# Four graph layers on eight cores: value weights loaded second, value bias added by TensorE, all orders planned anew

## The chip, the cores and the metric

The kernel runs on the eight cores of one Trainium2 chip. Each core works on 8 of the 64 graphs and talks to no other core. The metric is the device time in microseconds (us) of the slowest core.

## The reference

`x` is (64, 128, 256), `adj` is (64, 128, 128). Four residual layers follow one another, each on a normalised input:

```python
h = jnp.maximum(_layernorm(x, axis=-1), 0.0)
x = x + _L0_gnn_ref(h, adj, ...)   # adj * exp(q k^T), rows normalised, times value
h = jnp.maximum(_layernorm(x, axis=-1), 0.0)
x = x + _L1_gnn_ref(h, adj, ...)   # attention matrix used for two hops, relu
h = jnp.maximum(_layernorm(x, axis=-1), 0.0)
x = x + _L2_gnn_ref(h, adj, ...)   # masked softmax over axis 1, elu
h = jnp.maximum(_layernorm(x, axis=-1), 0.0)
x = x + _L3_gnn_ref(h, adj, ...)   # one softmax weight per node, times value
```

The change touches layer 0:

```python
query = jnp.einsum('bnd,od->bno', x, Wq_w) + Wq_b
keyt = jnp.einsum('bnd,od->bno', x, Wk_w) + Wk_b
value = jnp.einsum('bnd,od->bno', x, Wv_w) + Wv_b
weight = adj * jnp.exp(jnp.einsum('bqd,bkd->bqk', query, keyt))
weight = weight / jnp.sum(weight, axis=2, keepdims=True)
return jnp.einsum('bqk,bkd->bqd', weight, value)
```

Each row of `weight` sums to one, so the value bias can be added to every row of `value` or, once, to the result.

## The kernel before, in words

A core holds its 8 graphs as 4 pairs `p`, each with two halves `j`. Node rows lie on the 128 partitions. Nothing is looped: each engine has a straight list of steps, written by a planner. A step is a small function `do_name(p, j)`, its waits are `wait_ge` lines ahead of it, and the tables of `*_BANK` at the head of the file say which bank of PSUM each product uses. The two halves of a product, or two steps of different pairs, share an engine only by this written order; an engine never passes a step that waits.

Exact float32 products are made of float32r ones: an operand is split into an upper part (`h_hi`, `w_hi`) by ScalarE and a rest (`h_lo`, `w_lo`) by VectorE or GpSimd, and `accumulate` (line 68) adds hi·hi, hi·lo and lo·hi over the two halves of the features. So `do_keyq_hi` is 8 matmuls and `do_keyq_lo` 4, of 256 columns; `do_val0_hi` is 4 and `do_val0_lo` 2, of 258 columns.

Layer 0 runs like this for a pair: statistics (`do_stat0`, `do_aggr0`, VectorE), `do_negmean0`, `do_mom0`, `do_rstd0` (GpSimd), normalising half 0 on VectorE (`do_norm0_0`) and half 1 on GpSimd (`do_norm0_1`), transposes on TensorE (`do_turn0`), `do_hi0`, `do_lo0`, `do_h0`; then `do_keyq_*`, `do_val0_*`, `do_score0`, exponential (`do_exp0`), mask on GpSimd (`do_att0`), split (`do_att0_up`, `do_att0_rest`), `do_mix0`, and `do_x1` on VectorE, which writes the new `x`. Statistics of layer 1 follow (`do_stat1`, ..., `do_norm1`, `do_turn1`).

The key and query weights are first multiplied with each other by TensorE (`do_key_query_weights`, 8 matmuls on the two halves of `w_setup`), and split by `do_upper_kq` and `do_lower_kq`; the value weights come straight from HBM (`do_load_w0`, 257 KB) and are split by `do_upper_v0` and `do_lower_v0`. The other weights are split later (`do_lower_hop2`, `do_lower_hop10` on VectorE, `do_lower_vqk`, `do_lower_wh` on GpSimd). Three rows of biases for the hops are split on 32 partitions at a time (`do_hop_bias_upper`, `_copy`, `_lower`).

The value bias: TensorE spreads the bias column over all partitions (`do_value_rows`), VectorE subtracts one from it (`do_value_bias`; the one belongs to the elu of layer 2), and GpSimd adds it to the whole `x` of a pair, once the pair is normalised:

```python
def do_xb(p):
    last = pool.tensor_tensor(x[:, p], x[:, p], value_bias[:, 0:1, :].broadcast_to([P, G, D]), ALU.add)
```

All loads are issued by SyncE (SP) on one queue, in this order: x(0), the two halves of the setup weights, x(1), value weights, adjT(0), x(2), x(3), adjT(1), hop biases, and the rest. `do_warm_up` issues matmuls of 512 columns whose result nobody reads.

## Time and profile before

| | us |
|---|---|
| time, median of 3 runs (lowest to highest) | 101.21 (100.36 to 101.41) |
| the profiled execution, its own time | 99.97 |
| its span, slowest core (core 3) | 98.2 |
| spans of all cores | 96.0 to 98.2 |
| TensorE busy on core 3 | 91.3 (93%) |
| VectorE, ScalarE, GpSimd busy on core 3 | 66.1, 60.2, 48.4 |

The span goes from a core's first to its last instruction; the profiled execution took 1.77 us more than the longest span, for what lies around it. Busy time of TensorE counts overlapping matmuls up to their modelled ends, so where TensorE waits is better read from the start times of one matmul after another. "PE" is TensorE, "PEld" its weight load, "DVE" VectorE, "ACT" ScalarE, "POOL" GpSimd, "SPq" the queue of SyncE.

### The profile page before, as it was taken

Reading aid. Unit: us, or ns where it says so; the run is one execution under the profiler, and the core shown is the slowest. Engines: PE = TensorE matmul, PEld = TensorE weight load, DVE = VectorE, ACT = ScalarE, POOL = GpSimd, SP = SyncE. Lnnn points to the kernel's source line nnn. Section 1 sums busy time; section 2 is a strip of 40 time slices with the busy share of each in tenths; the row PEclk is TensorE's granted clock in tenths of the full one; section 3 lists DMA queues with packets and bytes.
Section 4 is the critical chain, followed back from the end, with each engine's and each line's share of the span. In section 5 each row is a group of like instructions: output and inputs, shape, how many; then the busy total and the mean of one; then the engine's idle time right before and its main releaser. Section 6 shows DMA issues by size and latency. Waiting matters only on the chain.

```text
span 98.2 us, 1815 instructions; the slowest of 8 cores (96.0 to 98.2 us)
## 1 busy us (share of the span) xinstructions
PE 91.3 (93%) x605; PEld 83.9 (85%) x605; DVE 66.1 (67%) x239; ACT 60.2 (61%) x187; POOL 48.4 (49%) x92
## 2 busy tenths in 40 slices
PE   3999889999999999999999999999999999989930
PEld 3788779999999899898899998988899898978920
DVE  2323695587996783958565771295969698898960
ACT  5000623469992674745418968579999999855500
POOL 3164259738999956377653254202352742712400
PEclk9999975589999999999999999999999999999995
DMA  2979999820000000000000000000000000030044
GB/s 40 290 158 296 238 274 326 271 104 0 0 0 0 3 10 0 0 0 0 0 0 0 7 0 0 0 0 0 0 7 0 3 0 0 0 103 7 7 149 171
DMA packets 4294, 6.05 MB, mean 62 GB/s; under 512 B 438, under 2 KB 2748, under 8 KB 4284
## 3 DMA queue, kind: packets, MB, share of 16 engines
q1 hardware_dynamic: 4284, 5.92, 21.6%
q8 instruction: 5, 0.08, 0.4%
q14 instruction: 5, 0.04, 0.1%
HBM read 4.87 MB, written 1.05 MB: 60 GB/s over the span
## 4 chain that ended last, share of the span: by engine, by line
PE 58%; POOL 10%; DVE 9%; ACT 9%; DMA 7%; SPq 2%; issue 1%; ACTq 0%
PE psum L68 33%; DMA w_all<-weights_in 7%; PE psum L1097 6%; PE psum L1212 2%; PE psum L1151 2%; PE psum L1197 2%; POOL w_lo L494 2%; PE psum L1162 2%; DVE y L1827 2%; POOL att_rest L443 2%; DVE x L1794 2%; PE psum L1273 2%; PE psum L1228 2%; PE psum L1157 1%; POOL x L436 1%
## 5 line engine op out<-in xcount | busy, mean ns | idle before, releaser
L68 PE MATMUL psum<-w_hi,h_hi 128*128 128x258 f32 (+4 forms) x84 | 27.3, 339 | 0.1
L68 PE MATMUL psum<-w_lo,h_hi 128*128 128x258 f32 (+4 forms) x84 | 25.6, 318 | 0.0
L68 PE MATMUL psum<-w_hi,h_lo 128*128 128x258 f32 (+4 forms) x84 | 20.0, 325 | 0.0
L68 PEld LDWEIGHTS psum<-w_hi,h_hi 128*128 128x128 f32 x84 | 16.4, 196 | 1.1 <-DVE x L1790 0.2
L68 PEld LDWEIGHTS psum<-w_lo,h_hi 128*128 128x128 f32 x84 | 16.5, 196 | 0.5
L68 PEld LDWEIGHTS psum<-w_hi,h_lo 128*128 128x128 f32 x84 | 13.5, 197 | 0.3 <-DVE h_lo L1774 0.2
L1103 PE MATMUL psum<-ones_r 128*128 128x512 f32 x19 | 7.6, 557 | 1.6 <-DVE val_upper L1659 1.6
L1103 PEld LDWEIGHTS psum<-ones_r 128*128 128x128 f32 x19 | 5.3, 286 | 2.7 <-DVE val_upper L1659 1.6
L436 POOL TENSOR_TENSOR x<-x,value_bias 128x512 f32<-128x512 f32 x4 | 5.1, 1276 | 3.0 <-DVE value_bias L1694 2.2
L483 POOL TENSOR_SCALAR leaky<-leaky,suminv 128x128 f32<-128x128 f32 x8 | 2.9, 370 | 6.3 <-DVE suminv L1786 6.1
L654 ACT ACTIVATE w_hi<-w_all 128x514 fp32r<-128x514 f32 x1 | 0.6, 634 | 7.8 <-DMA w_all<-weights_in 7.8
L463 POOL TENSOR_SCALAR alpha<-alpha,rowinv 128x128 f32<-128x128 f32 x8 | 2.9, 369 | 4.6 <-DVE rowinv L1749 4.4
L439 POOL TENSOR_TENSOR att<-att,adjT 128x256 f32<-128x256 f32 x4 | 3.1, 781 | 3.8 <-ACT att L678 3.8
L1740 DVE TENSOR_TENSOR hop_rest<-psum,hop_upper 128x512 fp32r<-128x512 f32 x4 | 2.8, 690 | 3.3 <-ACT hop_cols L690 3.3
L1151 PE MATMUL psum<-h,keyq_sb 128*128 128x128 f32 x32 | 4.9, 291 | 0.0
L1761 DVE SCALAR_TENSOR_TENSOR x<-psum,x 128x256 f32<-128x256 f32 x8 | 3.4, 419 | 2.2 <-PE psum L1097 2.2
L479 POOL TENSOR_TENSOR rstd<-squares,minus_half 128x2 f32<-128x2 f32 x4 | 2.8, 696 | 4.2 <-ACT y L725 4.2
L1757 DVE TENSOR_TENSOR hop_rest<-psum,hop_upper 128x512 fp32r<-128x512 f32 x4 | 2.7, 687 | 3.0 <-ACT hop_upper L709 3.0
L1097 PE MATMUL psum<-hop_upper,transT_upper 128*128 128x256 f32 x16 | 4.8, 297 | 0.0
L68 PE MATMUL psum<-h_hi,w_hi 128*128 128x256 f32 x16 | 4.3, 300 | 0.5 <-DVE w_lo L1667 0.5
L1698 DVE BATCH_NORM_STATS2 stats<-x 128x6 f32<-128x256 f32 x8 | 3.0, 415 | 2.5 <-DMA x<-x_in 2.5
L471 POOL TENSOR_TENSOR rstd<-squares,minus_half 128x2 f32<-128x2 f32 x4 | 2.8, 701 | 3.6 <-ACT y L717 3.6
(187 smaller groups left out, 280.4 us busy)
## 6 DMA issues: line engine op xcount, KB each, us to landing
x<-x_in SPq DMA_DIRECT2D x4, 256.0 KB, 6.2
y_out<-y SPq DMA_DIRECT2D x8, 128.0 KB, 2.0
w_all<-weights_in SPq DMA_DIRECT2D x1, 770.0 KB, 9.5
w_all<-weights_in SPq DMA_DIRECT2D x1, 642.0 KB, 10.3
w_setup<-setup_in SPq DMA_DIRECT2D x2, 262.5 KB, 4.3
adjT<-adjT_in SPq DMA_DIRECT2D x4, 128.0 KB, 8.3
w_turned<-turned_in SPq DMA_DIRECT2D x2, 256.0 KB, 8.3
adj<-adj_in SPq DMA_DIRECT2D x4, 128.0 KB, 9.5
```

The source lines that it names most:

```text
L68: last = pe.matmul(out, a, b, start=(start and n == 0), stop=(stop and n == len(steps) - 1), skip_group_check=seeded)
L436: last = pool.tensor_tensor(x[:, p], x[:, p], value_bias[:, 0:1, :].broadcast_to([P, G, D]), ALU.add)
L439: last = pool.tensor_tensor(att0[:, p], att0[:, p], adjT[:, p], ALU.mult)
L463: last = pool.tensor_scalar(alpha[:, p, j], alpha[:, p, j], rowinv1[:, p, j:j + 1], 1.0, ALU.mult, ALU.mult)
L471: last = pool.tensor_tensor(rstd2[:, p], squares2[:, p], minus_half[:, :], ALU.pow)
L479: last = pool.tensor_tensor(rstd3[:, p], squares3[:, p], minus_half[:, :], ALU.pow)
L483: last = pool.tensor_scalar(att2[:, p, j], att2[:, p, j], suminv2[:, p, j:j + 1], 1.0, ALU.mult, ALU.mult)
L1097: last = pe.matmul(out, a[:, p, j], b[:, p, j], start=False, stop=(a is transT_rest), skip_group_check=True)
L1103: last = pe.matmul(warm[:, :], ones_r[:, :], ones_r[:, 0:1].broadcast_to([P, 2 * D]), start=True, stop=True)
L1151: last = pe.matmul(score0(p)[:, j], keyq_sb[:, p, c, N * j:N * (j + 1)], h0[:, p, c, N * j:N * (j + 1)], start=(c == 0), stop=(c == C - 1))
L1698: last = vec.bn_stats(stats0[:, p, j], x[:, p, j])
L1761: last = vec.scalar_tensor_tensor(x[:, p, j], hop10(p)[:, j, D:2 * D], 0.0, x[:, p, j], ALU.max, ALU.add, accum_out=total2[:, p, j:j + 1])
```

## The change: what it does

1. `do_load_w0` is issued second, right behind x(0), ahead of the setup weights and x(1).
2. The value bias goes into the value product. `value_rows` is a tile of 128 partitions x 258, zero but for row 0 (upper part of the bias row, written by ScalarE) and row 32 (its rest, written by VectorE from a copy that ScalarE rounds). One more matmul in each `do_val0_hi`, with the all-ones tile as weights, adds the sum of these rows to all 128 rows of the product. `do_xb`, the four additions on GpSimd, is gone.
3. The order of steps on all engines, the waits that follow from it, and the tables of banks are planned anew, from landings of the loads that were measured, and with VectorE and GpSimd modelled as locking each other out in both directions. The first few rows of the tables stand for all of them.
4. The pair that is worked on third in layer 0 is now pair 3, not pair 2; in many steps half 1 now comes ahead of half 0 or the other way round. The second to last store is now that of (1, 0).

```diff
-TURN0_BANK = (3, 2, 5, 7)
+TURN0_BANK = (1, 5, 6, 5)
...
+        value_rows, value_rows_hi = (sb(n, D + 2, dt=F32R) for n in ("value_rows", "value_rows_hi"))
...
             do_load_x(0)
+            do_load_w0()
             do_load_setup(0)
             do_load_setup(1)
             do_load_x(1)
-            do_load_w0()
             do_load_adjT(0)
...
+            def do_zero_value_rows():
+                last = pool.memset(value_rows[:, :].bitcast(F32), 0.0)
+                last.then_inc(s_pool_constants, 1)
...
-            def do_xb(p):
-                last = pool.tensor_tensor(x[:, p], x[:, p], value_bias[:, 0:1, :].broadcast_to([P, G, D]), ALU.add)
...
+            def do_value_row_upper():
+                last = act.activation(value_rows[0:1, 1:D + 1], value_bias[0:1, 0], ACT.Copy)
+                last.then_inc(s_value_row_upper, 1)
+
+            def do_value_row_copy():
+                last = act.activation(value_rows_hi[32:33, 1:D + 1], value_bias[32:33, 0], ACT.Copy)
+                last.then_inc(s_value_row_upper, 1)
...
             def do_val0_hi(p, j):
-                last = accumulate(pe, val0(p)[:, j, 0:D + 2], [(h_hi[:, p, :, N * j:N * (j + 1)], w) for w in w_v0], start=True)
+                accumulate(pe, val0(p)[:, j, 0:D + 2], [(h_hi[:, p, :, N * j:N * (j + 1)], w) for w in w_v0], start=True, seeded=True)
+                last = pe.matmul(val0(p)[:, j, 0:D + 2], ones_r[:, :], value_rows[:, :], start=False, stop=False, skip_group_check=True)
...
+            def do_value_row_lower():
+                last = vec.tensor_tensor(value_rows[32:33, 1:D + 1], value_bias[32:33, 0], value_rows_hi[32:33, 1:D + 1].bitcast(F32), ALU.subtract)
+                last.then_inc(s_value_row_lower, 1)
```

**First place: VectorE, from the setup weights to the split of the key-query weights.** `w_lo<-psum,w_hi 128x2x257` is `do_lower_kq`, `w_lo<-w_all,w_hi 128x2x257` is `do_lower_v0`, `1x256` is `do_value_row_lower`. Before:

```order
L1675 TENSOR_TENSOR w_setup<-w_setup 128x2x3 [waits load_setup_1,load_setup_0]
L1698 BN_STATS stats<-x 128x6 [waits load_x_1]
L1698 BN_STATS stats<-x 128x6
L1702 BN_AGGR moments<-stats 128x2 [waits stat0] x2
L1778 TENSOR_SCALAR penalty<-adjT 128x256 [waits load_adjT_0]
L1667 TENSOR_TENSOR w_lo<-psum,w_hi 128x2x257 [waits weights_upper]
L1671 TENSOR_TENSOR w_lo<-w_all,w_hi 128x2x257
L1694 TENSOR_SCALAR value_bias<-psum 128x256 [waits small_products]
L1711 SCALAR_TENSOR_TENSOR h_lo<-psum,h_hi 128x512 [waits hi0]
```

After:

```order
L1698 TENSOR_TENSOR w_lo<-w_all,w_hi 128x2x257 [waits weights_upper]
L1738 TENSOR_SCALAR normed<-x,moments,rstd 128x256 [waits rstd0]
L1743 SCALAR_TENSOR_TENSOR h_lo<-psum,h_hi 128x512 [waits hi0]
L1702 TENSOR_TENSOR w_setup<-w_setup 128x2x3 [waits load_setup_1,load_setup_0]
L1722 TENSOR_SCALAR value_bias<-psum 128x256 [waits small_products]
L1730 BN_STATS stats<-x 128x6 [waits load_x_1]
L1730 BN_STATS stats<-x 128x6
L1734 BN_AGGR moments<-stats 128x2 [waits stat0] x2
L1694 TENSOR_TENSOR w_lo<-psum,w_hi 128x2x257 [waits weights_upper]
L1730 BN_STATS stats<-x 128x6 [waits load_x_2]
L1726 TENSOR_TENSOR value_rows<-value_bias,value_rows_hi 1x256
```

The split of the value weights, the first `h_lo` and the value bias moved ahead of the statistics of x(1); the split of the key-query weights still comes behind them.

**Second place: TensorE, the first value product and what follows it.** `w_hi,h_hi 128x258` is a value product, `w_turned` is `do_attention1`, `ident,normed` is `do_turn0`, `h_lo,w_hi` is `do_keyq_lo`, `h,keyq_sb` is `do_score0`. Before:

```order
L68 MATMUL psum<-w_hi,h_hi 128x258 [waits h0]
...
L1273 MATMUL psum<-w_setup,w_turned 128x2 [waits load_wt_0]
...
L68 MATMUL psum<-w_hi,h_lo 128x258 x4
L1130 MATMUL psum<-ident,normed 128x128 [waits weights_lower]
L1130 MATMUL psum<-ident,normed 128x128
L1130 MATMUL psum<-ident,normed 128x128 [waits norm0_1]
L1130 MATMUL psum<-ident,normed 128x128
L1151 MATMUL psum<-h,keyq_sb 128x128 x4
L1103 MATMUL psum<-ones_r 128x512
L1130 MATMUL psum<-ident,normed 128x128 [waits norm0_0]
```

After:

```order
L68 MATMUL psum<-w_hi,h_hi 128x258 [waits value_row_lower,value_row_upper]
...
L1162 MATMUL psum<-value_rows,ones_r 128x258
L1148 MATMUL psum<-ident,normed 128x128 [waits norm0_0]
...
L68 MATMUL psum<-h_lo,w_hi 128x256 x4
L1291 MATMUL psum<-w_setup,w_turned 128x2 [waits load_wt_0,biases]
...
L68 MATMUL psum<-h_hi,w_hi 128x256 [waits hi0]
...
L68 MATMUL psum<-w_hi,h_hi 128x258 [waits keyq_out]
...
L1162 MATMUL psum<-value_rows,ones_r 128x258
L1148 MATMUL psum<-ident,normed 128x128 [waits norm0_0,h0]
```

The new matmul stands in each value product, the first value product has new waits, and ahead of the third pair's transposes (the last row of each) stand products of pair 1 where there were a second value product of pair 0, its scores and a warm-up.

**Third place: VectorE, up to the normalising of the third pair** (`normed<-x,moments,rstd`, the last row of each piece). Before:

```order
L1877 CAST hop_bias<-hop_rows 32x256 [waits load_hops_0]
L1869 TENSOR_TENSOR w_lo<-psum,w_hi 128x2x2 [waits weights_upper]
L1690 TENSOR_SCALAR sij_half<-sij_half 128x1 [waits biases]
L1698 BN_STATS stats<-x 128x6
L1778 TENSOR_SCALAR penalty<-adjT 128x256 [waits load_adjT_1]
L1702 BN_AGGR moments<-stats 128x2 [waits stat0]
L1706 TENSOR_SCALAR normed<-x,moments,rstd 128x256 [waits rstd0]
```

After:

```order
L1730 BN_STATS stats<-x 128x6
L1909 CAST hop_bias<-hop_rows 32x256 [waits load_hops_0]
L1734 BN_AGGR moments<-stats 128x2 [waits stat0]
L1734 BN_AGGR moments<-stats 128x2 x2
L1913 CAST hop_rows_hi<-hop_rows 32x256 [waits load_hops_1]
L1743 SCALAR_TENSOR_TENSOR h_lo<-psum,h_hi 128x512 [waits hi0]
L1917 TENSOR_TENSOR hop_bias<-hop_rows,hop_rows_hi 32x256 [waits hop_biases]
L1901 TENSOR_TENSOR w_lo<-psum,w_hi 128x2x2 [waits weights_upper]
L1738 TENSOR_SCALAR normed<-x,moments,rstd 128x256 [waits rstd0]
```

All three steps on the hop biases and the `h_lo` of pair 1 now stand ahead of it.

## Rows read from the trace of the kernel before

**Rows 1.** Spans and granted clocks of two cores.

```profile
core 3: 98.2 us, clock 0.951
core 4: 96.9 us, clock 0.997
```

**Rows 2.** Stretches of core 4: length, PE PEld DVE ACT POOL busy, clock, DMA, GB/s.

```profile
40.00:80.00 40.00, 39.92 (x276) 36.59 (x275) 27.23 (x108) 29.90 (x104) 18.62 (x40) 1.00 0.00 1
```

**Rows 3.** Stretches of core 3, same columns.

```profile
12.00:14.00 2.00, 1.68 (x12) 1.48 (x11) 2.00 (x6) 0.60 (x1) 1.27 (x1) 0.88 0.96 253
16.00:18.00 2.00, 2.00 (x10) 2.00 (x11) 0.77 (x6) 0.69 (x2) 1.53 (x4) 0.50 1.05 277
```

**Rows 4.** TensorE of core 4 in order of time: start, length, what.

```profile
7.30 2.06 PE L1108 MATMUL psum<-w_setup 128*128 128x257 f32 x8
...
11.63 0.39 PE L68 MATMUL psum<-h_hi,w_hi 128*128 128x256 f32 x1
...
14.44 0.95 PE L1273 MATMUL psum<-w_setup,w_turned 128*128 128x2 f32 x8
15.25 0.36 PE L68 MATMUL psum<-w_hi,h_hi 128*128 128x258 f32 x1
15.45 0.28 PE L68 MATMUL psum<-w_lo,h_hi 128*128 128x258 f32 x1
15.57 0.28 PE L68 MATMUL psum<-w_hi,h_hi 128*128 128x258 f32 x1
...
16.73 1.06 PE L1151 MATMUL psum<-h,keyq_sb 128*128 128x128 f32 x8
17.54 0.46 PE L1103 MATMUL psum<-ones_r 128*128 128x512 f32 x1
17.84 0.38 PE L1130 MATMUL psum<-ident,normed 128*128 128x128 f32 x2
```

**Rows 5.** The chains that ended last, where `do_turn1(0)` starts: core 4, core 3.

```profile
32.50 0.44 PE psum L1162 x2
```

```profile
33.63 0.44 PE psum L1162 x2
```

**Rows 6.** First use of the loads: core 4, then core 5 and core 2.

```profile
6.92 0.20 DVE L1675 TENSOR_TENSOR w_setup<-w_setup 128x6 f32<-128x6 f32 x1 [0.15 <-DMA w_setup<-setup_in]
8.55 0.76 DVE L1698 BATCH_NORM_STATS2 stats<-x 128x6 f32<-128x256 f32 x2 [1.43 <-DMA x<-x_in]
9.22 0.30 DVE L1702 BATCH_NORM_AGGREGATE moments<-stats 128x2 f32<-128x6 f32 x2
9.72 0.63 ACT L654 ACTIVATE w_hi<-w_all 128x514 fp32r<-128x514 f32 x1 [7.72 <-DMA w_all<-weights_in]
10.88 0.69 DVE L1667 TENSOR_TENSOR w_lo<-psum,w_hi 128x514 fp32r<-128x514 f32 x1 [0.33 <-ACT w_hi L650]
```

```profile
9.10 0.64 ACT L654 ACTIVATE w_hi<-w_all 128x514 fp32r<-128x514 f32 x1 [7.09 <-DMA w_all<-weights_in]
```

```profile
10.04 0.63 ACT L654 ACTIVATE w_hi<-w_all 128x514 fp32r<-128x514 f32 x1 [8.03 <-DMA w_all<-weights_in]
```

**Rows 7.** GpSimd's addition of the bias, core 3.

```profile
L436 POOL TENSOR_TENSOR x<-x,value_bias 128x512 f32<-128x512 f32 x4 | 5.1, 1276 | 3.0 <-DVE value_bias L1694 2.2 <-DVE normed L1706 0.7
```

**Rows 8.** GpSimd and VectorE of core 4 side by side.

```profile
14.56 1.28 POOL L436 TENSOR_TENSOR x<-x,value_bias 128x512 f32<-128x512 f32 x1 [0.68 <-DVE normed L1706]
14.73 1.25 DVE L1877 CAST hop_bias<-hop_rows 32x256 fp32r<-32x256 f32 x1
```

```profile
23.58 0.54 DVE L1881 CAST hop_rows_hi<-hop_rows 32x256 fp32r<-32x256 f32 x1
26.79 0.69 DVE L1885 TENSOR_TENSOR hop_bias<-hop_rows,hop_rows_hi 32x256 fp32r<-32x256 f32 x1
```

**Rows 9.** The last results of core 4: `do_expcol3f`, `do_outv`.

```profile
92.35 0.20 ACT L778 ACTIVATE expcol<-shift 128x1 f32<-128x1 f32 x1 [1.16 <-DVE shift L1846]
...
93.50 0.48 DVE L1827 SCALAR_TENSOR_TENSOR y<-psum,soft,x 128x256 f32<-128x256 f32 x1
```

1147 lines of the change are left out of this document (582 added, 565 removed).

## The prediction, made before the changed kernel had run

> **What bounds the kernel now.** I first read the spans and clocks of the cores [rows 1]: the slowest, core 3, is also the one with the lowest clock. I then read the stretches. On core 4, which kept its clock, TensorE is busy for 39.92 of the 40 us from 40 to 80 [rows 2]: there it is the bound, and work of other engines costs nothing unless it makes TensorE stop. What can be won lies before, where TensorE starts, and behind, where it runs out of work. So I read TensorE's matmuls one by one on core 4. Its first product of layer 0 (`do_keyq_hi(0)`) starts at 11.63 [rows 4] and the first transposes of layer 1 at 32.50 [rows 5], 20.87 us later.
>
> How much of this is waiting? One matmul of 256 or 258 columns starts 0.12 behind the one before it, and 0.20 behind when the kind changes; 8 score matmuls take 17.54 - 16.73 = 0.81, the 8 narrow ones of `do_attention1` 15.25 - 14.44 = 0.81, a warm-up 0.30 [rows 4]. The order has 92 wide products in this stretch (4 x 8 + 3 x 4 for keys, 6 x 6 values, 4 x 3 mixes): 11.0 us. 24 score matmuls and 12 transposes at 0.10: 3.6. Two attention products: 1.6. Two warm-ups: 0.6. One bias sum: 0.1. About 12 changes of kind at 0.08: 1.0. That is 17.9 us of work, so **3.0 us of waits**, and I trust this sum to 0.5.
>
> What makes TensorE wait there? The chain of waits of core 4 runs through GpSimd for most of that stretch, up to the 32.50. GpSimd spends 5.1 us of it on adding the value bias, 4 times 1.28 [rows 7]. It also blocks VectorE: a cast of 32 x 256 took 1.25 us beside such an addition, while its twin took 0.54 away from one [rows 8].
>
> **The change part by part**, in us against the profiled execution (99.97).
>
> *Value weights second.* The same five loads are on the queue up to x(1) as were before up to the value weights, so x(1) should land where those did, at 9.72 on core 4 (9.10 on core 5, 10.04 on core 2), instead of 8.55 [rows 6]. The setup weights are pushed back by what 257 KB took there, 9.72 - 8.55 = 1.2, from 6.92 to 8.1. Of the products on them (8 in 9.01 - 7.30 = 1.7 or less, as a warm-up follows) the second half is left, about 1.0 with the bias rows: ready 9.1, split by ScalarE by 9.8. VectorE comes later: x(1) at 9.72, statistics and aggregates 0.76 + 0.2, so `do_lower_kq` at 10.7 instead of 10.88 [rows 6]. The first product moves from 11.63 to 11.45: **-0.2**. Bounds: -0.8 if x(1) lands as on core 5, +0.7 if the setup weights land 1.5 later than I take.
>
> *TensorE adds the bias.* Eight matmuls of 258 columns at 0.12 [rows 4]: **+1.0** on the engine that is the bound; nothing covers them, though while TensorE waits anyway they are free (0 is the lower end). The row's split costs two activations of one partition on ScalarE and one subtraction on VectorE. No such row is in the trace; between 0.15 (a narrow vector operation) and 0.54 (the cast of 32 partitions) [rows 8] I take 0.35 each. ScalarE sits idle then. On VectorE it ends near 12.1, and TensorE is at that point at 12.4, so it is hidden by `do_keyq_hi(0)`; if x(2), which VectorE awaits just ahead of it, landed 1 us late, 0.7 would show. The zeroing of `value_rows` on GpSimd ends before the first statistics do: free.
>
> *The additions on GpSimd go.* 5.1 us leave GpSimd. What is late next is VectorE. I followed the new order by hand from 11.45: product for keys 1.0, value product 0.6, four pieces of pairs 1 and 0 with changes of kind 1.2, attention 0.8, keys of pair 1 1.0, value product 0.6: TensorE arrives at the transposes of pair 3 at 16.7. VectorE must by then have normalised pair 3. From `do_lower_kq` (ends 11.4) come statistics, the bias row, the normalising of pair 1, two more statistics, two penalties, the small sums: 14.4, with 0.38 for one statistic and 0.30 for an operation of 256 elements or a pair of aggregates [rows 6], and small ones at 0.1; then one more statistic, the cast (0.54 each with its copy), three aggregates, `h_lo` (0.6, as a split of nearly its width takes 0.69 with its overlap), the rest of the hop bias (0.6), the normalising (0.35): 17.6. So a wait of 0.9 is left there; with the cast at 1.25 as before it is 1.6, with casts at 0.3 it is 0.4. From there I found TensorE without a wait over 0.3 up to `do_turn1(0)`, and put 0.4 for all I did not see: waits of 1.3 in place of 3.0, **-1.7** (bounds -2.6, +0). One warm-up fewer in this stretch: **-0.3** [rows 4].
>
> The Trainium skill, "SBUF — State Buffer", section "Who interferes with whom", bears on this: the second port pair of VectorE is an exclusive lock shared with GpSimd, a cast can take it, and whoever issues first holds the other up for its whole instruction. The 1.25 against 0.54 agrees. By the rule alone both casts would lose their delay wherever GpSimd is idle, the wait would be 0.4, and the sum below 0.5 lower.
>
> *The middle.* From 32.50 to about 84 TensorE had no room to improve [rows 2]. A new order can only add a stop. Bounds 0 and +1.0, the latter from 3.0 of waits in 20.9 where the planner before had left some; I take **+0.3**.
>
> *The tail.* `do_shift3f(3, 1)` comes ahead of four small steps. The exponential behind it waited 1.16 us for it, until 92.35 [rows 9]. These steps are some 0.3 long; the last output at 93.50 can be that much earlier, less a new wait of `do_w3rowf` for a reciprocal (0.1): **-0.15**, bounds -0.4 and +0.4. One store more stands between the last two outputs; it fits into the time between them.
>
> *The clock.* Core 3 ran at half clock from about 13.5 to 20.4 (0.50 in its stretch from 16 to 18) [rows 3], which loses some 3.4 us of work, and yet came to the transposes of layer 1 only 33.63 - 32.50 = 1.1 behind core 4 [rows 5]: the rest fell into waits that it would have had anyway. With 1.3 of waits left in place of 3.0 up to 1.7 more of such a loss would show. It need not happen in each run, so I put **+0.3**.
>
> Sum: -0.2 + 1.0 - 1.7 - 0.3 + 0.3 - 0.15 + 0.3 = **-0.75**. Profiled: 99.97 to 99.2. The median of the runs is 101.21, 1.24 above the profiled one, and I shift it by the same: **100.4**.
>
> **The rivals.**
>
> *The waits only move (no change).* VectorE has as much to do in the first 20 us as before, and three steps on the hop biases now stand ahead of the transposes that TensorE needs. If the wait there is 1.6 and the rest brings what core 4 showed elsewhere (another 0.8), 2.4 of waits stay and -1.7 becomes -0.6: sum +0.3, 101.5. Between it and the forecast lies 101.0. For it: TensorE was busy most of the stretch even with GpSimd on the chain. Against: 5.1 us are really gone from the engine on the chain.
>
> *The plan holds (more gain).* Waits 0.6, x(1) early, no loss from the clock, none in the middle: -0.6 + 1.0 - 2.4 - 0.3 - 0.3 = -2.6 against the profile, 98.6. For it: the landings that the plan assumes were measured. Against: the order before left 3.0.
>
> *The clock gate (slower).* The place is 7 to 12 us. Before, TensorE went from warm-ups into the setup products without a stop; now it must wait for their later landing (8.1 against warm-ups and transposes ending near 7.5, as the setup products start at 7.30 behind the warm-ups [rows 4]) and again in front of 11.45. If for this the clock is at 1.2 GHz for 7 us on every slowest core and once more for as long, nothing soaks up the second: 3.4 us, less 1.0 that waits hide, on top of the forecast: 102.8. It turns the sign once more than 1.6 us of half clock are added on the slowest core. For it: core 3 shows such a fall, and it is the slowest [rows 1, 3]. Against: core 4, with the same order and the same pauses, kept 0.997 [rows 1], so pauses do not suffice by themselves. The Trainium skill, "TensorE: Matmul & The Clock Gate", Part 1, says that half clock is the default and activity releases it; by this the new pauses weigh against the change.
>
> That the change does not do what it says is out: the new matmul and the missing additions stand in the order.
>
> **How the numbers follow.** Chances: forecast 0.42 (99.5 to 101.0), waits only move 0.26 (100.8 to 101.8), plan holds 0.17, clock 0.15. A measurement of this kernel can tell about 1% from no change: faster is below 100.2, slower above 102.2. Faster: 0.42 x 0.5 + 0.17 + a little of the second = 0.41. Slower: 0.13 of the clock case, 0.04 of the second = 0.17. Same: 0.42. Range: from the middle of the plan case to where the clock case begins, 98.6 to 102.4.
>
> **What would show it.** Of the changed kernel, on a core at full clock: the first key product near 11.4; `do_turn1(0)` near 32.3, with a value half and a low key product of pair 3 already done; a stop of about 1 us before the transposes of pair 3; casts of the hop biases near 0.5; TensorE without stops from 33 to 83; last output some 0.8 earlier. It is wrong if the setup weights land beyond 9, if TensorE waits over 2.5 us before 32, if stops appear in the middle, or if several cores show 0.50 of the clock.

## The result, and the profile after

The changed kernel takes **96.43 us** (median of 4 runs, 96.24 to 96.72), the kernel before, on the same chip, 100.78 (4 runs, 100.05 to 101.41): ratio 0.957, 95% interval 0.949 to 0.965. I had forecast 100.4 with a range from 98.6: too high, and outside the range. On two other chips the same kernel took 96.25 and 95.90 us beside 99.88 and 98.99 of before, ratios 0.969 (0.964 to 0.974) and 0.970 (0.967 to 0.973). On the first chip the kernel before did worse than on the others; what can be said of that is told under the clock.

The profiled execution of the changed kernel took 96.50 us (before: 99.97). Its two cores that answer to [rows 1], with span and clock:

```profile
core 3: 94.6 us, clock 0.994
core 4: 94.5 us, clock 0.995
```

Core 4, which kept its clock in both, is 2.4 us shorter; the slowest core is 3.6 us shorter (98.2 to 94.6), since none lost its clock. (The slowest of the cores that kept it stood at 97.3 before, 2.7 more than now.) TensorE of core 4 in order of time (start, length, what), to be held against [rows 4] and [rows 5]:

```profile
7.92 0.66 PE L1148 MATMUL psum<-ident,normed 128*128 128x128 f32 x4 [1.81 <-DVE normed L1738]
8.42 1.03 PE L1126 MATMUL psum<-w_setup 128*128 128x257 f32 x4
...
9.72 1.03 PE L1126 MATMUL psum<-w_setup 128*128 128x257 f32 x4
...
12.42 0.39 PE L68 MATMUL psum<-h_hi,w_hi 128*128 128x256 f32 x1
...
17.43 0.28 PE L68 MATMUL psum<-w_lo,h_hi 128*128 128x258 f32 x1
17.55 0.28 PE L1162 MATMUL psum<-value_rows,ones_r 128*128 128x258 f32 x1
18.02 0.41 PE L1148 MATMUL psum<-ident,normed 128*128 128x128 f32 x2 [0.19 <-DVE normed L1738]
...
31.93 0.60 PE L1181 MATMUL psum<-ident,normed 128*128 128x128 f32 x4
```

The first key product (12.42) is 0.8 later than before, not earlier. A bias matmul takes its 0.12. Ahead of pair 3's transposes I had drawn a stop of 0.9; from 17.55 to 18.02 it is 0.35. From 12.42 to the transposes of layer 1 it is 19.51 us; the first matmul there stood at 32.02 in the trace of before, 20.39 behind its first key product. (The row of the chain that I had used, 32.50, is that of the second graph's transposes: my 3.0 us of waits were 2.5.)

ScalarE and VectorE of core 4 at the first use of the loads, for [rows 6]:

```profile
6.18 0.63 ACT L656 ACTIVATE w_hi<-w_all 128x514 fp32r<-128x514 f32 x1 [4.18 <-DMA w_all<-weights_in]
...
9.97 0.60 ACT L672 ACTIVATE h<-psum 128x512 f32<-128x512 f32 x1 [0.76 <-DVE h_lo L1743]
10.60 0.42 ACT L664 ACTIVATE value_rows_hi<-value_bias 1x256 fp32r<-1x256 f32 x1
11.04 0.60 ACT L652 ACTIVATE w_hi<-psum 128x514 fp32r<-128x514 f32 x1
```

```profile
6.85 0.69 DVE L1698 TENSOR_TENSOR w_lo<-w_all,w_hi 128x514 fp32r<-128x514 f32 x1 [2.70 <-ACT w_hi L656]
7.46 0.41 DVE L1738 TENSOR_SCALAR normed<-x,moments,rstd 128x256 f32<-128x256 f32 x1
...
10.26 0.74 DVE L1730 BATCH_NORM_STATS2 stats<-x 128x6 f32<-128x256 f32 x2
...
11.67 0.69 DVE L1694 TENSOR_TENSOR w_lo<-psum,w_hi 128x514 fp32r<-128x514 f32 x1 [0.45 <-ACT w_hi L652]
```

The value weights are there at 6.18, but pair 0 now stands behind them: VectorE normalises it at 7.46, behind the subtraction of the value weights, TensorE waits for that (1.81) before it turns to the setup weights, and ScalarE rounds the key weights only behind `h0(0)` and the copy of the bias row, at 11.04. VectorE's subtraction waits for that (0.45). On core 3, where the value weights were used at 4.92, the setup weights are what is late, in both halves (TensorE, first half, then second):

```profile
8.19 1.13 PE L1126 MATMUL psum<-w_setup 128*128 128x257 f32 x4 [0.83 <-DMA w_setup<-setup_in]
...
9.95 0.43 PE L1143 MATMUL psum<-ident,w_setup 128*128 128x128 f32 x2 [0.41 <-DMA w_setup<-setup_in]
```

GpSimd and VectorE of core 4 side by side, for [rows 8]: the casts first, then a pair later on.

```profile
15.35 0.26 DVE L1909 CAST hop_bias<-hop_rows 32x256 fp32r<-32x256 f32 x1
...
15.87 0.32 DVE L1913 CAST hop_rows_hi<-hop_rows 32x256 fp32r<-32x256 f32 x1
```

```profile
19.70 1.22 DVE L1897 TENSOR_TENSOR w_lo<-w_all,w_hi 128x1024 fp32r<-128x1024 f32 x1
```

```profile
17.51 0.70 POOL L443 TENSOR_SCALAR normed<-x,negmean,rstd 128x256 f32<-128x256 f32 x1
...
19.71 1.75 POOL L443 TENSOR_SCALAR normed<-x,negmean,rstd 128x256 f32<-128x256 f32 x1
```

The casts take 0.26 and 0.32, where one took 1.25 beside an addition. In the other direction, GpSimd's normalising takes 1.75 instead of 0.70 when VectorE's long subtraction started just ahead of it.

The tail, which [rows 9] only touched. Kernel before, core 4, GpSimd and VectorE:

```profile
83.84 1.29 POOL L487 TENSOR_TENSOR y<-y,x 128x512 f32<-128x512 f32 x1 [0.60 <-ACT y L766]
```

```profile
83.89 1.52 DVE L1794 SCALAR_TENSOR_TENSOR x<-normed,x 128x256 f32<-128x256 f32 x1
...
85.34 0.41 DVE L1790 SCALAR_TENSOR_TENSOR x<-psum,x 128x256 f32<-128x256 f32 x1
```

Changed kernel, core 4, the same two, and its last output:

```profile
81.01 1.28 POOL L497 TENSOR_TENSOR y<-y,x 128x512 f32<-128x512 f32 x1 [0.29 <-ACT y L778]
```

```profile
81.45 0.69 DVE L1831 SCALAR_TENSOR_TENSOR h_lo<-psum,h_hi 128x512 fp32r<-128x512 f32 x1 [1.31 <-ACT h_hi L766]
82.06 0.75 DVE L1822 SCALAR_TENSOR_TENSOR x<-psum,x 128x256 f32<-128x256 f32 x2
82.72 0.45 DVE L1826 SCALAR_TENSOR_TENSOR x<-normed,x 128x256 f32<-128x256 f32 x1
...
91.27 0.48 DVE L1859 SCALAR_TENSOR_TENSOR y<-psum,soft,x 128x256 f32<-128x256 f32 x1
```

Before, `x3` of VectorE waits out GpSimd's addition of outputs (1.52 instead of 0.42), and the next `elu_pos`, on which TensorE's adjacency product waits, stands behind it. After, that addition runs beside instructions that read PSUM, and nothing is longer. I had not looked at this pair. TensorE of core 4, from `do_mix2(3, 0)` to the first transposes of pair 3, before and after:

```profile
82.27 1.13 PE L1212 MATMUL psum<-h,leaky 128*128 128x256 f32 x4
...
86.08 0.43 PE L1241 MATMUL psum<-ident,normed 128*128 128x128 f32 x2
```

```profile
80.62 1.13 PE L1231 MATMUL psum<-h,leaky 128*128 128x256 f32 x4
...
83.89 0.41 PE L1260 MATMUL psum<-ident,normed 128*128 128x128 f32 x2
```

That is 3.81 us before and 3.27 after.

All experiments are read by the same four stretches of TensorE, as medians over the cores of the profiled execution with a clock of 0.985 or more: up to the first key product; from there to the first transposes of layer 1; to the last transposes of stage 3 (`do_turn3`); to the last value product of stage 3. From the start of its last matmul to the end of the span it is another 4.1 to 5.1 us by kernel, with the last outputs and their stores.

| kernel | first key product | to layer 1 | to last turn3 | tail | cores |
|---|---|---|---|---|---|
| before | 11.46 | 20.38 | 49.45 | 10.66 | 7 |
| changed | 12.04 | 19.51 | 48.28 | 9.74 | 8 |
| difference | +0.58 | -0.87 | -1.17 | -0.92 | |

The sum is -2.4, as on core 4. The first column varies from core to core (11.43 to 12.77 in the changed kernel) with the landing of loads; the medians of the others repeat to 0.01 over three profiled executions of the changed kernel, while single cores differ by up to 0.6 in the second. Work has moved across both inner marks. Of the third column, ten matmuls (a value half and the low key product of pair 3) are done in the second. And two matmuls of 384 columns (`do_vqk_lo(1, 1)`) stand behind the last `do_turn3` before and ahead of it after. So 0.3 of the tail's 0.92 is only work on the other side of the mark. A mark with the same steps behind it in both orders is `do_mix2(3, 0)`: from the transposes of layer 1 to it 50.21 us before and 48.70 after, from it to the last value product 9.93 and 9.32. Read so, the second and third stretch together go from 70.59 to 68.21, **-2.4**, and the tail is **-0.6**.

### The profile page after: what moved, and what is told of

It reads as the page before. It is cut to its first block, busy times and chain, and to the rows that moved or that the text cites. A ratio compares the mean times of both kernels' runs of the same rounds, so it can differ in the third digit from the quotient of the medians.

```text
span 94.6 us, 1841 instructions; the slowest of 8 cores (93.6 to 94.6 us)
## 1 busy us (share of the span) xinstructions
PE 87.7 (93%) x612; PEld 80.4 (85%) x612; DVE 62.3 (66%) x240; ACT 61.0 (65%) x189; POOL 45.8 (48%) x89
## 4 chain that ended last, share of the span: by engine, by line
PE 82%; DMA 8%; DVE 4%; SPq 2%; issue 1%
PE psum L68 45%; DMA w_setup<-setup_in 8%; PE psum L1115 6%; PE psum L1231 4%; PE psum L1170 4%; PE psum L1176 3%; PE psum L1181 2%; PE psum L1236 2%; PE psum L1216 2%; DVE y L1859 2%; PE psum L1148 2%; PE psum L1247 1%; PE psum L1196 1%; PE psum L1162 1%; PE psum L1201 1%; PE psum L1227 1%
## 5 line engine op out<-in xcount | busy, mean ns | idle before, releaser
L1121 PE MATMUL psum<-ones_r 128*128 128x512 f32 x18 | 6.7, 519 | 1.4 <-DVE val_upper L1686 1.4
L477 POOL TENSOR_SCALAR normed<-x,negtotal 128x256 f32<-128x256 f32 x4 | 2.3, 589 | 9.1 <-ACT negtotal L725 9.1
L1772 DVE TENSOR_TENSOR hop_rest<-psum,hop_upper 128x512 fp32r<-128x512 f32 x4 | 2.7, 687 | 4.4 <-ACT hop_cols L701 2.9
L489 POOL TENSOR_TENSOR rstd<-squares,minus_half 128x2 f32<-128x2 f32 x4 | 2.8, 698 | 5.8 <-ACT y L737 5.8
L668 ACT ACTIVATE h_hi<-psum 128x512 fp32r<-128x512 f32 x4 | 2.4, 602 | 4.8 <-PE psum L1148 4.8
L1747 DVE TENSOR_TENSOR val_rest<-psum,val_upper 128x512 fp32r<-128x512 f32 x4 | 2.8, 690 | 3.8 <-ACT val_upper L685 2.4
L749 ACT ACTIVATE h<-psum,rstd 128x256 f32<-128x256 f32 x8 | 3.8, 472 | 2.1 <-PE psum L68 2.1
L705 ACT ACTIVATE hop_upper<-psum 128x512 fp32r<-128x512 f32 x4 | 2.4, 595 | 3.5 <-PE psum L68 3.5
L1231 PE MATMUL psum<-h,leaky 128*128 128x256 f32 x16 | 4.6, 390 | 0.0
L468 POOL TENSOR_SCALAR normed<-x,negmean,rstd 128x256 f32<-128x256 f32 x8 | 4.4, 554 | 0.3
```

The costliest lines, as they stand in the source:

```text
L468: last = pool.tensor_scalar(normed[:, p, j, 0:D], x[:, p, j], negmean1[:, p, j:j + 1], rstd1[:, p, j:j + 1], ALU.add, ALU.mult)
L489: last = pool.tensor_tensor(rstd3[:, p], squares3[:, p], minus_half[:, :], ALU.pow)
L749: last = act.activation(wh_sb[:, p, j], wh(p)[:, j, 0:D], ACT.Identity, scale=rstd2[:, p, j:j + 1])
L1121: last = pe.matmul(warm[:, :], ones_r[:, :], ones_r[:, 0:1].broadcast_to([P, 2 * D]), start=True, stop=True)
L1231: last = pe.matmul(mix2(p)[:, j], att2[:, p, j], wh_sb[:, p, j], start=True, stop=True)
L1747: last = vec.tensor_tensor(val0_rest[:, p, :, 0:D], val0(p)[:, :, 1:1 + D], val0_upper[:, p, :, 0:D].bitcast(F32), ALU.subtract)
```

## The experiments

Each kernel was timed against the kernel before on its chip: 4 to 12 runs of each, before 11 to 31. "Span" is the median over all runs of the spans of cores with a clock of 0.985 or more: 96.6 to 96.7 for before on every chip. The changed kernel itself was timed in two of the five groups of runs only; where a variant of it ran in another (later addition, two additions, exchange undone, loads in the old order, idle matmuls), its time is held against that of another group, and the stretches say more.

### Parts of the change in the order of before

Value weights second, nothing else:

```
 do_load_x(0)
+do_load_w0()
 do_load_setup(0)
 do_load_setup(1)
 do_load_x(1)
-do_load_w0()
```

> The kernel before, with one thing changed: the value weights are loaded second instead of fifth. Theory A (what the changed kernel's trace suggests: the setup weights, on which the longest early chain hangs, land about 1 us later, and the two 128x514 roundings and the subtraction behind them stay where they are in the queues): first key product near 12.4 us instead of 11.63, time slower by 0.4 to 0.8 us. Theory B (my prediction: the scalar engine no longer waits for the value weights at 9.72, so that the key chain gains): first key product near 11.4, time 0.2 us shorter.

Measured: 99.18 us, before 99.17, ratio 0.999 (0.995 to 1.002). Stretches 11.91, 20.01, 49.47, 10.69. The span is 96.9 against 96.6. The first key product is 0.45 later in the one profiled execution of each, so theory A has the direction (it had said 12.4) and B, my prediction, is wrong; the next stretch gives 0.37 back, which neither had, and the time is that of before.

The bias through TensorE, queues otherwise in the order of before:

```
-do_xb(0) ... do_xb(3)            # GpSimd
+do_value_row_copy(); do_value_row_upper()   # ScalarE, behind do_hi0(0)
+do_value_row_lower()             # VectorE, behind do_lo0(0)
+last = pe.matmul(val0(p)[:, j, 0:D + 2], ones_r[:, :], value_rows[:, :], ...)
```

> The kernel before, in its own order, with the value bias added by TensorE: the four 128x512 additions of GpSimd are gone, 8 matmuls and three short row operations come in. Theory A (the additions held up VectorE, GpSimd's own chain of means and roots, and so TensorE; the order matters less): the waits of TensorE between the first key product and the first turning of stage 1 fall from 3.0 us to under 1.5, work grows by 0.96, time 0.6 to 1.5 us shorter. Theory B (what the additions cost only goes away in a new order, as the engines wait for each other elsewhere in this one): within 0.4 us of before, since the 0.96 us of matmuls take what the waits give.

Measured: ratio 0.975 (0.968 to 0.982), median 98.27 beside 99.17; span 94.7 against 96.6, **-1.9**. In three of the six runs a core lost its clock, which is why the median says less. Stretches 11.31, 19.08, 49.35, 10.70. The second is 1.3 shorter although the matmuls came in. Theory A.

Without additions and without anything in their place, the other queues as they are:

```
-do_xb(0) ... do_xb(3)            # GpSimd
```

> The kernel before without the four additions and with nothing in their place (so this kernel leaves the value bias out). It prices the additions alone, and with the run that adds the bias on TensorE, the matmuls and row operations in this order. Theory A (additions cost TensorE 2.4 us of waits, the matmuls 0.96 us give back part): core spans at full clock 2.3 to 2.9 us under before, that is 0.5 to 1.0 under the kernel with the bias on TensorE. Theory B (the matmuls fill waits that would stand there anyway): within 0.4 us of that kernel.

Measured: 97.37 beside 98.90, ratio 0.981 (0.974 to 0.988); span 94.8. Stretches 11.38, 18.63, 49.35, 10.69. The additions cost TensorE 1.75 us in the second stretch, of 2.5 us that it waited there. The eight matmuls with their waits give 0.45 of it back (19.08), not 0.96, and in span the two kernels are equal: nearer to theory B.

The output addition of the tail later in GpSimd's queue:

```
-do_out(0)
 pool.wait_ge(s_square3, 8)
 do_rstd3(3)
+do_out(0)
```

> The kernel before, with GpSimd's 128x512 addition of the outputs (at 83.84 us, 1.29 us long) moved behind the last root of stage 3 in its queue, so that it runs at about 88. Theory A (a two-way lock: VectorE's x<-normed,x at 83.89 took 1.52 us instead of 0.42 because it waited for this addition): that instruction takes 0.42 us again, TensorE's stop before 85.81 goes, time 0.4 to 0.8 us shorter. Theory B (the 1.52 us have another cause, or the stop before 85.81 is replaced by the next wait of the tail): the time stays within 0.2 us.

Measured: 99.27, ratio 1.003 (0.999 to 1.007). Stretches 11.62, 20.47, 49.48, 10.62. `x3` takes its 0.42 again, but the addition now meets another instruction (core 3, GpSimd, VectorE, TensorE):

```profile
87.72 1.27 POOL L487 TENSOR_TENSOR y<-y,x 128x512 f32<-128x512 f32 x1
```

```profile
88.03 0.98 DVE L1812 TENSOR_TENSOR shift<-w,negmax 128x2 f32<-128x2 f32 x1
```

```profile
89.29 0.38 PE L1236 MATMUL psum<-expcol,ones_r 128*128 128x2 f32 x2 [0.47 <-ACT expcol L762]
```

An operation on 128 x 2 elements, 0.16 elsewhere, takes 0.98, and TensorE waits for what follows from it. In 12 runs, 50 of 96 cores then stood under 0.985; in the profiled one the clock of six cores fell at about 90 us, where in the kernel before it fell at 94 or later. So the lock is confirmed and the gain is not: theory A on the mechanism, B on the time.

All three at once:

```
+do_load_w0() second; bias through TensorE; do_out(0) behind do_rstd3(3)
```

> The kernel before with all three edits at once: value weights second, value bias through TensorE, the output addition later; every other instruction in the order of before. Theory A (the parts make the gain): at least 2 of the 4.3 us of the whole change, near 98.5. Theory B (the new order of all queues makes it): under 1 us, 100 or above; what is left to 96.4 is then the order's.

Measured: 98.43 beside 99.17, ratio 0.991 (0.987 to 0.994); span 95.0. Stretches 12.63, 18.67, 49.34, 10.64, over four cores. The gain of 0.7 in the median is what theory B says, though its time of 100 or above is not, since the kernel before stood at 99.17 here; the 1.6 in span lies between the two. That is worse than the bias alone (94.7): the first key product comes later (12.01 over all eight cores, 11.39 with the bias alone), and 44 of 96 cores lost some clock, in the profiled execution at the end. In this order the parts do not add up.

The queue position in the tail, on top of the bias through TensorE:

```
 do_elu_pos(3, 0)
+do_elu_pos(3, 1)
 do_x3(3, 0)
-do_elu_pos(3, 1)
```

> The kernel before with the value bias through TensorE (as in the earlier run of that name), and one exchange more: VectorE computes the positive half of pair 3's second graph (elu_pos) ahead of x3 of the first graph, so that the waiting x3 (1.52 us instead of 0.42 beside GpSimd's output addition) has nobody of the critical chain behind it. Theory A (the lock costs the tail through this queue position): TensorE's stop before the adjacency product of pair 3 goes, from the last turning of stage 3 to the end 0.4 to 0.9 us shorter than 10.7 us, and 0.4 to 0.9 shorter on cores at full clock. Theory B (as when the addition was moved: the stop comes back a few instructions later): within 0.2 us.

Measured: 96.97 beside 98.90, ratio 0.977 (0.971 to 0.983); span 94.7 as without it. Tail 10.69. The adjacency product that waits for `elu_pos` (`do_adjk(1, 0)`) comes 0.45 earlier, the transposes of pair 3 behind it do not: `x3` still waits (1.00), and they wait for it. Theory B.

### Parts of the change taken back

The changed kernel itself, to measure by:

> The changed kernel itself, unchanged, as the measure of the three runs beside it. All theories: 96.2 to 96.8 us, ratio to before 0.955 to 0.975, and core spans at full clock of 94.0 to 94.2 us.

Measured: 96.25, span 93.9, no core under 0.985. Stretches 12.17, 19.50, 48.28, 9.75.

Four additions put back on GpSimd, into a scratch buffer:

```
+last = pool.tensor_tensor(scratch[:, p], value_bias..., value_bias..., ALU.add)   # 128x512, x4
```

> The changed kernel with four 128x512 additions put back on GpSimd at the places where before had them, written to a scratch buffer that nobody reads, so that only their time and their use of SBUF come back. Theory A (these additions are what held VectorE, GpSimd's chain and TensorE up): 1.5 to 2.5 us slower than the changed kernel, with VectorE's short casts of the hop bias at 0.6 to 1.3 us again. Theory B (the new order is what took the waits away, and has room for them: GpSimd idles from 13.5 to 15.9 us): under 0.5 us slower.

Measured: 98.25, 2.0 more than the changed kernel beside it; span 95.9. Stretches 11.84, **21.39**, 48.28, 9.74: all of it before layer 1. Core 6, GpSimd, VectorE, TensorE:

```profile
13.40 2.08 POOL L449 TENSOR_TENSOR scratch<-value_bias 128x512 f32<-128x512 f32 x2
```

```profile
13.38 1.21 DVE L1747 TENSOR_SCALAR normed<-x,moments,rstd 128x256 f32<-128x256 f32 x1
14.51 0.41 DVE L1739 BATCH_NORM_STATS2 stats<-x 128x6 f32<-128x256 f32 x1
14.85 0.79 DVE L1819 TENSOR_SCALAR penalty<-adjT 128x256 f32<-128x256 f32 x1
...
16.62 0.26 DVE L1918 CAST hop_bias<-hop_rows 32x256 fp32r<-32x256 f32 x1
```

```profile
14.65 0.44 PE L1157 MATMUL psum<-ident,normed 128*128 128x128 f32 x2 [0.47 <-DVE normed L1747]
...
19.29 0.41 PE L1157 MATMUL psum<-ident,normed 128*128 128x128 f32 x2 [0.76 <-DVE normed L1747]
```

The additions are a little shorter than those of before (1.04 each, 1.28 before). VectorE's normalising takes 1.21 instead of 0.41, the penalty 0.79 instead of 0.28, the statistics between them are untouched, and TensorE pays at both of its next transposes. Theory A; the casts, which I named as the sign, were clear of the additions here.

Only the first two of them:

```
-do_dummy_add(2)
-do_dummy_add(3)
```

> The changed kernel with only the first two of the four scratch additions on GpSimd, at 13.4 to 15.5 us. With all four it was 2.0 us slower. Theory A (the lock at pair 1's and pair 3's normalising makes most of it): 1.2 to 1.8 us slower than the changed kernel, all of it between 13 and 20 us. Theory B (the two later additions, which only stand in GpSimd's own queue ahead of the attention products, cost more): under 0.8 us slower.

Measured: 97.51; second stretch 20.83, 1.33 more than the changed kernel, the rest unchanged. Theory A: the two that meet VectorE's normalising make two thirds.

Without the eight bias matmuls:

```
-last = pe.matmul(val0(p)[:, j, 0:D + 2], ones_r[:, :], value_rows[:, :], ...)
```

> The changed kernel without the 8 matmuls that add the value bias (so this kernel leaves the value bias out; the row operations that feed them stay). Theory A (TensorE is the bound, and each costs its 0.12 us): 0.9 to 1.0 us shorter, near 95.5. Theory B (the new order hides some of them in places where TensorE would wait anyway): 0.3 us or less.

Measured: 96.03 beside 96.25; span 93.45 against 93.9. Second stretch 19.12 against 19.50: 0.4 for eight matmuls of 0.12. Nearer to theory B; more than half stand where TensorE would have waited.

The exchange in the tail undone:

```
 do_elu_pos(3, 0)
+do_x3(3, 0)
 do_elu_pos(3, 1)
-do_x3(3, 0)
```

> The changed kernel with that exchange undone (x3 of the first graph again between the two elu_pos). Theory A (what counts is that GpSimd's addition is already over, which it is at 82.3 us when x3 starts at 82.4): within 0.2 us of the changed kernel. Theory B (the order alone makes the tail's gain): 0.4 to 0.9 us longer.

Measured: 96.28, span 93.8, tail 9.84 against 9.75. Theory A: 0.1.

GpSimd's addition one place later:

```
-do_out(0)
 pool.wait_ge(s_square3, 6)
 do_rstd3(2)
+do_out(0)
```

> The changed kernel with GpSimd's output addition for pair 0 moved one place back in its queue, behind the root for pair 2, so that it runs at about 83.4 us instead of 81.0, beside VectorE's x3 and norm3 of pair 3. Theory A (the lock: VectorE's instructions with both operands in SBUF wait for the addition to end at 84.7): one of them takes 1.0 to 1.5 us instead of 0.42, TensorE's turnings behind it come 0.5 to 0.9 us later, time 0.4 to 0.9 us longer. Theory B (the tail's gain has nothing to do with the addition): within 0.2 us.

Measured: 97.15, tail **10.74** against 9.75, everything ahead of it unchanged (11.88, 19.50, 48.27). Core 4, GpSimd, VectorE, TensorE:

```profile
83.22 1.27 POOL L497 TENSOR_TENSOR y<-y,x 128x512 f32<-128x512 f32 x1
```

```profile
82.96 1.68 DVE L1802 TENSOR_SCALAR normed<-x,total 128x256 f32<-128x256 f32 x2
```

```profile
84.69 0.44 PE L1260 MATMUL psum<-ident,normed 128*128 128x128 f32 x2 [0.40 <-DVE normed L1802]
```

Two operations that together took 0.61 take 1.68. From `do_mix2(3, 0)` to the first of these transposes it is 4.23 us, 3.26 in the changed kernel and 3.80 before. Theory A, by this one line: the place of an addition of 1.27 us is worth 1.0, more than the 0.6 that the change won in the tail. It holds up another instruction than before (the normalising, not `x3`).

### The start and the clock

Loads in the order of before, queues of the changed kernel:

```
 do_load_x(0)
-do_load_w0()
 do_load_setup(0)
 do_load_setup(1)
 do_load_x(1)
+do_load_w0()
```

> The changed kernel with its loads in the order of before (value weights fifth), and every queue as it is. Theory A (ScalarE's and VectorE's queues have the value weights in front, so pair 0's rounding waits for them at about 9.7 us): first key product at 13.0 to 13.6, time 0.8 to 1.4 us longer. Theory B (the setup weights land 1 us earlier and make up for it): within 0.3 us.

Measured: 101.69, 5 us more than the changed kernel on the other chips, ratio to before 1.029 (1.026 to 1.032). Far beyond theory A's 1.4. The first key product came at 17.45 (median of eight), where A had 13.0 to 13.6. Not one core kept 0.985. Core 4 by stretches: length, TensorE's busy time, clock, share of the DMAs, GB/s:

```profile
8.00:12.00 4.00, 1.52 (x6) 0.53 1.05 279
12.00:14.00 2.00, 2.00 (x8) 0.50 0.93 292
14.00:22.00 8.00, 8.00 (x60) 0.93 0.71 226
```

The scalar queue had the value weights in front, so pair 0 stood behind the fifth load; TensorE then waited 4.3 us for its first transposes, which started at 10.48 where the changed kernel has 7.92, and the key weights were computed at half clock. What I expected counted less than this wait, and the clock not at all.

A start of my own: setup weights second, value weights fourth, pair 1 fifth, the queues adapted:

```
 SP:   x(0), setup(0), setup(1), w0, x(1)
 ACT:  do_hi0(0), do_h0(0), do_upper_v0(), do_upper_kq(), do_value_row_copy(), do_value_row_upper()
 DVE:  do_norm0_0(0), do_lo0(0), ..., do_lower_v0(), do_lower_kq(), do_stat0(1, 1), do_stat0(1, 0), ...
```

> The changed kernel with a start of my own: setup weights second, value weights fourth and pair 1 fifth, the roundings of the value weights behind those of pair 0, the copies of the bias row behind the rounding of the key weights, and VectorE's statistics of pair 1 behind the subtraction of the key weights. Theory A (the chain setup weights, key product, rounding, subtraction sets the first key product, and everything behind it moves with it): first key product at 11.0 to 11.4 instead of 12.42 us, time 0.8 to 1.3 us shorter, near 95.4. Theory B (the next thing late is pair 1 or the value row, so the gain is lost before the first turning of stage 1): within 0.3 us of the changed kernel.

Measured: 97.21 beside 96.25. First key product 10.96 on the three cores that kept their clock, 11.39 over all eight (12.17 in the changed kernel), 0.8 to 1.2 earlier as theory A has it; then 20.94 instead of 19.50: all lost again, as B has it (on core 4 TensorE idles 0.53 before the first value product, for the bias row, and 0.35 before the transposes behind it, for normalising). On top, 17 of 48 cores lost clock, where the changed kernel lost it on none. The same with four idle matmuls in those waits:

```
+do_fill(2)     # ahead of the waits of do_val0_hi(0, 0)
+do_fill(2)     # behind do_val0_hi(0, 0)
```

> The first start of my own again (the one in which a third of all cores lost the clock between 13 and 21 us), with four idle matmuls on TensorE in the two places where it waits near 12.5 and 13.7 us. Theory A (the clock falls because TensorE stood there): fewer than 1 core in 20 below 0.985, slowest core near the others, time 0.5 to 0.9 us under that kernel, near 96.4, while cores at full clock stay at 94.6 to 94.9. Theory B (the fall has another cause, as the load of the whole chip): as many cores fall as before, and the time is the same or longer.

Measured: 96.95, stretches 11.52, 20.95, 48.28, 9.74, and 0 of 48 cores under 0.985. The slowest core went from 95.4 to 95.1, cores at full clock stayed at 94.7. Theory A on the number of cores; the gain in time, 0.3, is under what it had. The two kernels ran on different chips. Of the kernel before, 14 of 88 cores stood under 0.985 on the first and 6 of 96 on the second, so part of the difference may be the chip's. Core 2 by stretches (same columns as above), first without, then with the idle matmuls:

```profile
12.00:14.00 2.00, 1.50 (x12) 1.00 0.94 219
14.00:22.00 8.00, 7.76 (x38) 0.50 0.77 255
```

```profile
12.00:14.00 2.00, 1.91 (x15) 1.00 0.93 281
14.00:22.00 8.00, 7.71 (x64) 1.00 0.69 227
```

But core 3 of the first kernel, in the same execution, stood longer than core 2 and kept its clock:

```profile
12.00:14.00 2.00, 1.14 (x9) 1.00 0.97 289
14.00:22.00 8.00, 7.72 (x68) 1.00 0.72 232
```

Which of the cores falls is thus not read from the length of the stops.

A second start: loads as before, key weights ahead of value weights in ScalarE's and VectorE's queues, pair 1 normalised right behind the bias row:

```
 SP:   x(0), setup(0), setup(1), x(1), w0
 ACT:  do_hi0(0), do_h0(0), do_upper_kq(), do_upper_v0(), do_value_row_copy(), do_value_row_upper()
 DVE:  ..., do_lower_kq(), do_lower_v0(), do_value_row_lower(), do_norm0_0(1), do_stat0(2, 1), ...
```

> The changed kernel with a second start of my own: loads in the order of before (pair 1 fourth, value weights fifth), but pair 0 is turned and rounded ahead of the weights, the key weights' rounding and subtraction come ahead of the value weights', and pair 1's second normalising right behind the bias row. Theory A (the first start lost its 1.1 us because pair 1 and the bias row came late, and these now come early): first key product at 11.0 to 11.4, first turning of stage 1 at 30.8 to 31.2, time 0.6 to 1.1 us under the changed kernel. Theory B (the loads of pairs 2 and 3 or of the hop weights set the pace behind it, or the clock falls on some cores as with the first start): within 0.3 us or slower.

Measured: 95.63 us; span 93.35, no core under 0.985. First key product 11.38, then 19.90. And once more beside the changed kernel:

> The changed kernel, unchanged, beside the second start on one chip. All theories: 96.2 to 96.5 us, first key product 11.5 to 12.5 us after the core's start, no core under a clock of 0.985.

> The second start once more, beside the changed kernel. Theory A (the key chain and pair 1 both come earlier): 0.5 to 0.8 us under the changed kernel of the same chip, 95.5 to 95.8. Theory B (the earlier 0.6 us were a difference between chips or variants): within 0.2 us of it.

Measured: 95.90 for the changed kernel (span 93.65) and 95.71 for the second start (span 93.4; stretches 11.05, 19.89, 48.29, 9.74 against 11.77, 19.50, 48.27, 9.75). It is the fastest of all kernels run here, by 0.2 us on this chip, and that is less than a measurement tells; its 0.7 us at the start are given back by 0.4 in the next stretch. Nearer to theory B.

## Why the prediction was wrong

The forecast was -0.75 us against the profiled execution; it became -3.47, from 99.97 to 96.50. By its own terms, on cores at full clock unless said:

| term | forecast | measured |
|---|---|---|
| value weights second | -0.2 | +0.6 |
| bias on TensorE | +1.0 | +0.4 |
| additions gone, new order, one warm-up fewer, the middle | -1.7 -0.3 +0.3 = -1.7 | -2.8 |
| tail | -0.15 | -0.6 |
| clock, slowest core | +0.3 | -1.2 |
| sum | -0.75 | -3.6 |

The tail is counted from `do_mix2(3, 0)`. The clock's 1.2 is what core 3 won beyond core 4; against the slowest core that kept its clock (97.3) it would be 0.9.

*Value weights second: the sign was wrong.* The step that failed is "ready 9.1, split by ScalarE by 9.8": the split began at 11.04. I followed the landings, 8.1 for the setup weights, and left out that pair 0's normalising stands in VectorE's queue behind the value weights, the setup products in TensorE's behind its turning, and the split in ScalarE's behind `h0(0)` and a copy. On core 4 that chain decides, on core 3 a second half that landed at 9.95. The experiment in the order of before puts the loads alone at +0.45, and the second start, with the key weights first in both queues, has the first key product 0.7 to 0.8 earlier.

*TensorE adds the bias: right mechanism, size too large.* Each matmul takes 0.12, as I said. Taken out, they give 0.38 in one order and 0.45 in the other: I had "0 is the lower end" and took the upper one, with 2.5 us of waits in the same stretch.

*The additions go: too small.* I had "waits of 1.3 in place of 3.0". The additions alone are worth 1.75 in the order of before and 1.9 in the new one, already my whole term; the rest of this row, 0.9 to 1.0, is the new order's and the missing warm-up's (68.21 against 69.19 of the kernel with the bias alone, up to `do_mix2(3, 0)`). The detail on which I hung it went as in the lower of my cases: casts at 0.26 and 0.32, the stop at 0.35 where I said 0.9 and gave 0.4 for short casts. I had that number, by the exclusive lock that the Trainium skill, "SBUF — State Buffer", section "Who interferes with whom", describes, and took the middle instead. And I looked at the casts only; VectorE's normalising of 128 x 256, beside which an addition puts 0.8 us and which TensorE awaits directly, I did not price.

*The middle: the +0.3 did not come.* I gave it +0.3 for stops; TensorE is busy without one in both, and the third stretch got 1.17 shorter because work moved across its ends: ten matmuls, 1.2 us, now stand ahead of layer 1, where there had been waits, and 0.3 came in from the tail. Up to `do_mix2(3, 0)` it is 1.51 shorter; some 0.3 of that is not accounted for.

*The tail: the step that I missed altogether.* I costed `do_shift3f(3, 1)` and four small steps. The 0.6 us come from GpSimd's output addition, which no longer holds VectorE: 0.54 of them lie between `do_mix2(3, 0)` and the first transposes of pair 3 (3.80 before, 3.26 after), and the addition put 2 us later costs 1.0 us there (4.23). The two single edits in the order of before, another queue position and a later addition, only moved the stop, so the gain takes a place of the addition at which it holds up nothing. The same section of the Trainium skill says that an instruction of VectorE with two inputs in SBUF contends with a reading instruction of GpSimd; the trace before had it, 1.52 instead of 0.42, in plain sight beside the addition at 83.84.

*The clock: the sign was wrong.* I argued that with fewer waits a loss of clock would show more. In the changed kernel there was no loss to show: none of 128 cores stood under 0.985, where of before 57 of 608 did, and 43 of 76 executions had one. As the slowest core sets the time, this is 0.9 to 1.2 us in the profiled executions. In the five groups of runs that were timed together, the slowest core of before stood at 97.05 to 98.1 (median by group), 0.4 to 1.4 above its cores at full clock; that of the changed kernel 0.4 to 0.5 above, which is what the last of eight makes by itself. So there the clock is worth 0 to 0.9. Probably the first chip, where the change won 4.3% and not 3.0 or 3.1%, had more such falls; its timed runs of before have no clocks to show it.

Why no core falls is shown only in part. That stops can do it is likely from my own start: 17 of 48 cores fell, and 0 of 48 with idle matmuls in two stops, though on another chip; and with the loads in the old order, where TensorE stood for 4.3 us (core 4), all 48 fell. This agrees with what the Trainium skill, "TensorE: Matmul & The Clock Gate", Part 1, says of activity releasing the throttle; I had used this sentence for the slower rival only. But the stops that the additions made are not what lets the clock fall: with the additions gone in the order of before, 13 of 144 cores still fell (bias through TensorE, no additions, exchange in the tail; five of them in one execution of 105.06 us), about the share of before, and with additions back in the changed kernel none of 80 did, though TensorE stood 1.3 to 1.9 us more. So it hangs on something else in the new order, before or beside these stops. The value weights loaded second, alone, had 1 of 96 cores fall, beside 24 of 248 of before on that chip; but the second start, with the loads in the order of before, had none of 96, so this load is not needed for it. Which part of the new order does it is open.

Of the rivals, "the plan holds" (98.6) had the mechanism and was still 2 us short, by tail and clock; it deserved more than 0.17. "The clock gate" has a true core: with pair 0 behind the fifth load it came out at 101.69. In the changed kernel TensorE waits 1.8 us before 7.92 and no core fell.

What stays open, beside the clock: how the 0.9 to 1.0 us of the new order up to `do_mix2(3, 0)` divide among its many exchanges and the missing warm-up. I did not try them one by one.

## What to carry to other kernels

Before pricing work on GpSimd, lay its instructions beside those of VectorE in time and look for any that take a multiple of their twins: that is what the work costs, and it hides in VectorE's rows. A stop of the bound engine that is removed by one exchange usually comes back a few instructions later, so judge an edit by the stretch up to the next fixed point, not by the stop, and take as fixed point a step with the same work behind it in both orders. And where some core is seen at half clock, give the clock a term of its own and count cores over many runs, since the slowest of eight cores sets the time and one trace does not say how often one falls.

## What the runs showed of the hardware

- Held by a 128 x 512 addition of GpSimd (1.0 to 1.3 us) were, on VectorE: a TENSOR_SCALAR of 128 x 256 (1.21 instead of 0.41), a SCALAR_TENSOR_TENSOR with both inputs in SBUF (1.52 instead of 0.42), a TENSOR_TENSOR of 128 x 2 (0.98 instead of 0.16), a cast (1.25 instead of 0.26). Not held were statistics (0.41) and anything with an input in PSUM (0.69 for 128 x 512). So the size of the held instruction does not decide; of those seen, none with an input in PSUM was held, and of those with all inputs in SBUF all but the statistics were.
- It works both ways: beside VectorE's 1.22 us subtraction, GpSimd's normalising took 1.75 instead of 0.70.
- A row operation on one partition, 1 x 256, takes 0.42 us on ScalarE and on VectorE, as much as VectorE's 128 x 256.
- A lower clock near the end (50 of 96 cores with the later addition) costs little: the span at full clock was 96.8, of the others 97.05.
- Short stops were enough for a fall on some cores and not on others: core 2 of my first start, with idle times of 0.50 and 0.24 us, went to 0.50 of the clock; core 4 beside it, with 0.53 and 0.35, kept 1.00.
